# Ten of 22 chunks of masked products turned by VectorE in squares of 32, and several waits made narrower

### What is the reference?

```python
xn = layernorm(x)
s  = silu(xn @ w_gate.T)                 # branch a
_, idx = top_k(-abs(s), I // 2)          # per token: the 1376 smallest in size
s[rows, idx] = 0.0
s  = (s * (xn @ w_up.T)) @ w_down.T
y  = (silu(xn @ W_gate.T) * (xn @ W_up.T)) @ W_down.T   # branch b
x  = x + s * silu(y)
```

### What does the change do?

TensorE now turns the first 12 chunks of the masked products. VectorE turns the last ten, in 64 transposes per block, each of 32 partitions by 10 (for the last columns 9) squares of 32x32, eight after each of the first eight low parts of the down projection of a, from `prods` straight into `hid_a`, without PSUM. ScalarE waits for the last of them ahead of the split of chunk 12. The other parts: the splits of chunks 0 to 2 come after copies 6 and 7 and after all copies; the last two chunks of a down projection wait each for its own weights and split; the last of the output sums moves behind the next block's low parts of x; ScalarE's wait for the staged stores moves from ahead of the search to the first silus of branch b; the staged tiles are handled one tile earlier, and ahead of that tile's own split; GpSimd starts its first low part only after the normalisation, and its first one of w_down a only after the last low part of branch b's hidden chunks.

```diff
--- before.py
+++ after.py
@@ -54,7 +54,11 @@
 ROUNDS_AT = (0, 1, 3, 4)
 CHECK_AT = 5
 MASKS_AT = (7, 10, 13, 16)
-EARLY = 9
+
+
+TURN_PE = 12
+SQUARE = 32
+SQUARES_STEP = 8
 LOOP4 = NJ // 4 - 1
 OUT_POOL = 3
 assert TILES % RING == 0 and B0 % RING == 0 and BD0 % RING == 0 and AD0 % RING == 2
@@ -94,8 +98,8 @@
 
 def stage_at(m):
 
-    s = (m - 4) // 2
-    return s if m % 2 == 0 and 0 <= s < NJ else None
+    s = (m - 3) // 2
+    return s if m % 2 == 1 and 0 <= s < NJ else None
 
 
 def width(m):
@@ -216,6 +220,7 @@
         turned = sem("turned")
         ha_even = sem("ha_even")
         ha_odd = sem("ha_odd")
+        ha_squares = sem("ha_squares")
         ad_mm = sem("ad_mm")
         ad_free = sem("ad_free")
         out_ready = sem("out_ready")
@@ -315,8 +320,8 @@
                         spill(m - 2)
                     elif b == 1 and m < 2:
                         spill(TILES - 2 + m)
-                    if b == 0 and stage_at(m - 2) is not None:
-                        spill_stage(stage_at(m - 2))
+                    if b == 0 and stage_at(m - 1) is not None:
+                        spill_stage(stage_at(m - 1))
                     if b == 0 and stage_at(m + 2) is not None:
                         load_stage(stage_at(m + 2))
                     between(b, m)
@@ -355,11 +360,11 @@
                     ins.then_inc(tiles_done, 1)
 
                 def down_last(m, hid_n, at, mm):
-                    weights(m)
-                    weights(m + 1)
-                    pe.wait_ge(hid_lo, hid_n + 2)
                     for t in range(NT):
-                        for j in (NJ - 2, NJ - 1):
+                        for n, j in enumerate((NJ - 2, NJ - 1)):
+                            if t == 0:
+                                weights(m + n)
+                                pe.wait_ge(hid_lo, hid_n + n + 1)
                             ins = down_tile(t, (at + j) % RING, j % RING, last=(j == NJ - 1))
                             if t == NT - 1:
                                 ins.then_inc(tiles_done, 1)
@@ -452,21 +457,18 @@
                 down_rest(BD0, 0, bd_mm)
 
                 pe.wait_ge(masked, b * NT + NT)
-                for j in range(NJ):
+                for j in range(TURN_PE):
                     if j < 8:
                         pe.wait_ge(g_ready, b * NT + (j // 2 + 1))
-                    elif j < NJ - 1:
-                        pe.wait_ge((ha_even, ha_odd)[j % 2], b * (NJ // 2) + (j - 8) // 2 + 1)
-                    if j == NJ - 2:
-                        pe.wait_ge(ha_odd, b * (NJ // 2) + (j - 7) // 2 + 1)
-                    rows = P if j < NJ - 1 else TAIL
+                    else:
+                        pe.wait_ge((ha_even, ha_odd)[j % 2], b * (TURN_PE // 2) + (j - 8) // 2 + 1)
                     for t in range(NT):
-                        ins = pe.transpose(ps[0:rows, j % 8, t * P:(t + 1) * P], prods[:, t, j * P:j * P + rows], ident[:, :])
+                        ins = pe.transpose(ps[:, j % 8, t * P:(t + 1) * P], prods[:, t, j * P:(j + 1) * P], ident[:, :])
                     ins.then_inc(turned, 1)
 
                 def after_turn(t):
-                    turns = (NJ - 1 - 2 * t) // 8 * 4 + t + 1
-                    return [(ha_even, b * (NJ // 2) + turns), (ha_odd, b * (NJ // 2) + turns)]
+                    turns = (TURN_PE - 1 - 2 * t) // 8 * 4 + t + 1
+                    return [(ha_even, b * (TURN_PE // 2) + turns), (ha_odd, b * (TURN_PE // 2) + turns)]
 
                 down(AD0, b * (2 * NJ) + NJ, AD0 % RING, 0, 0, True, (3, 0, 1, 2), after_turn)
                 down_rest(AD0, NJ, ad_mm)
@@ -527,17 +529,17 @@
                     elif done == B0 - 1:
                         for t in range(NT):
                             silu_a(NS, t, REST)
-                    hi(b, m)
                     if first_block and stage_at(m) is not None:
                         hi_stage(stage_at(m))
-
-                if first_block:
-                    for q in range(STAGES):
-                        act.wait_ge(stage_spilled[q], 16 * len(range(q, NJ, STAGES)))
+                    hi(b, m)
+
                 act.wait_ge(stored, b * (16 * NT) + 16)
 
                 def silu_b(i, c, rows=P, tiles=1):
                     act.wait_ge(tiles_done, b * TILES + i * (2 * PAIRS) + (B0 + 2 * c + tiles + RING))
+                    if first_block and i < STAGES and c == 0:
+
+                        act.wait_ge(stage_spilled[i], 16 * len(range(i, NJ, STAGES)))
                     act.activation(hid_b[0:rows, i * PAIRS + c, :], ps[0:rows, 2 * c, :], ACT.Silu).then_inc(b_silu, 1)
 
                 def group(i):
@@ -589,23 +591,27 @@
                         act.wait_ge(tiles_done, b * TILES + (AD0 + RING))
                     act.activation(silu_g[:, t, :], ps[:, 2 * t:2 * t + 2, :], ACT.Silu).then_inc(g_ready, 1)
 
-                for j in range(1, NJ, 2):
-                    act.wait_ge(turned, b * NJ + (j + 1))
-                    rows = P if j < NJ - 1 else TAIL
-                    act.activation(hid_a[0:rows, j, :], ps[0:rows, j % 8, :], ACT.Copy).then_inc(ha_odd, 1)
-                    c = (j - EARLY) // 4
-                    if j >= EARLY and (j - EARLY) % 4 == 0 and c < AHEAD:
-                        act.wait_ge((ha_even, ha_odd)[c % 2], b * (NJ // 2) + (c // 2 + 1))
-                        hid_split(c, hid_a[:, c, :])
-
-                act.wait_ge(ha_even, b * (NJ // 2) + NJ // 2)
-                act.wait_ge(ha_odd, b * (NJ // 2) + NJ // 2)
+                def split_turned(c):
+                    act.wait_ge((ha_even, ha_odd)[c % 2], b * (TURN_PE // 2) + (c // 2 + 1))
+                    hid_split(c, hid_a[:, c, :])
+
+                for j in range(1, TURN_PE, 2):
+                    act.wait_ge(turned, b * TURN_PE + (j + 1))
+                    act.activation(hid_a[:, j, :], ps[:, j % 8, :], ACT.Copy).then_inc(ha_odd, 1)
+                    if j == 7:
+                        split_turned(0)
+                for c in range(1, AHEAD):
+                    split_turned(c)
+                act.wait_ge(ha_even, (b + 1) * (TURN_PE // 2))
+                act.wait_ge(ha_odd, (b + 1) * (TURN_PE // 2))
                 hi(b, AD0 + AHEAD - 1)
                 for j in range(NJ):
                     if j < NJ - 1:
                         hi(b, AD0 + j + AHEAD)
                     if j + AHEAD < NJ:
                         act.wait_ge(tiles_done, b * TILES + (AD0 + j + 1 + RING))
+                        if j + AHEAD >= TURN_PE:
+                            act.wait_ge(ha_squares, b + 1)
                         hid_split((j + AHEAD) % RING, hid_a[:, j + AHEAD, :], P if j + AHEAD < NJ - 1 else TAIL)
                 if b < NB - 1:
                     for m in range(AHEAD - 1):
@@ -642,10 +648,16 @@
 
             for b in range(NB):
                 for m in range(TILES):
+                    if b == 0 and m == 0:
+
+                        pool.wait_ge(xn_normed, 2 * NT)
+                    elif b == 0 and m == AD0:
+
+                        pool.wait_ge(hid_lo, NJ)
+                    if b == 0 and stage_at(m) is not None:
+                        low_stage(stage_at(m))
                     if is_split(b, m) and (b == 0 or m >= AHEAD - 1):
                         low(b, m)
-                    if b == 0 and stage_at(m) is not None:
-                        low_stage(stage_at(m))
                 if b < NB - 1:
                     for m in range(AHEAD - 1):
                         low(b + 1, m)
@@ -710,6 +722,12 @@
 
             ROUND_STEPS = DVE_ROWS + 3
             CHECK_STEPS = ACT_ROWS + 2
+
+            def last_outputs(b):
+                for t in range(OUT_POOL, NT):
+                    dve.wait_ge(xres_landed[t], b * 16 + 16)
+                    dve.wait_ge(ad_free, b * NT + (NT + t + 1))
+                    dve.tensor_tensor(x_res[:, t, :], x_res[:, t, :], silu_g[:, t, :], ALU.add).then_inc(out_last, 1)
 
             def run(b, last_block):
                 def search_round(n):
@@ -741,6 +759,9 @@
                     dve.wait_ge(xn_hi, b * KC + (k + 1))
                     dve.tensor_tensor(xnT[:, 1, k, :], ps[:, k, :], xnT[:, 0, k, :].bitcast(F32), ALU.subtract).then_inc(xn_ready, 1)
 
+                if b > 0:
+                    last_outputs(b - 1)
+
                 def prod_keys(s, wide):
                     cols = slice(s * SLAB, s * SLAB + wide)
 
@@ -842,15 +863,31 @@
 
                 dve.wait_ge(masked, b * NT + NT)
 
-                for j in range(0, NJ, 2):
-                    dve.wait_ge(turned, b * NJ + (j + 1))
+                for j in range(0, TURN_PE, 2):
+                    dve.wait_ge(turned, b * TURN_PE + (j + 1))
                     dve.tensor_copy(hid_a[:, j, :], ps[:, j % 8, :]).then_inc(ha_even, 1)
-                    c = (j - EARLY - 1) // 4
-                    if j > EARLY and (j - EARLY - 1) % 4 == 0 and c < AHEAD:
```

(25 more changed lines are left out.)

### Where does the old version spend its time?

One profiled execution on the slowest core, in us unless ns is written; L12 is line 12 of the kernel. 1 busy time (PEld: TensorE's weight loads), 2 busy tenths in 40 slices (PEclk: granted clock), 3 DMA queues, 4 the chain that ended last, 5 costly groups with the idle time before them and its releaser, 6 DMA issues.

```text
span 2933.9 us, 31449 instructions
## 1 busy us (share of the span) xinstructions
PE 2880.4 (98%) x12992; PEld 2399.9 (82%) x12992; DVE 1563.3 (53%) x1824; ACT 1234.1 (42%) x1246; POOL 658.3 (22%) x282
## 2 busy tenths in 40 slices
PE   7998999999999999999999999999999999999999
PEld 6887788888788888888888888888888888888887
DVE  3223878864412387795141258879322117787821
ACT  3334887432222366642122246663212225666220
POOL 4664343014544200000044410000005440000000
PEclk9999999999999999999999999999999999999999
DMA  5666887559523455555632345555553325555554
GB/s 194 238 235 253 276 280 273 214 179 342 191 96 96 147 187 198 188 197 187 230 129 94 99 158 197 189 196 191 211 200 120 100 91 182 192 193 194 192 196 171
DMA packets 99887, 549.96 MB, mean 187 GB/s; under 512 B 10977, under 2 KB 10977, under 8 KB 52961
## 3 DMA queue, kind: packets, MB, share of 16 engines
q1 hardware_dynamic: 99808, 548.97, 53.3%
HBM read 449.31 MB, written 99.61 MB: 187 GB/s over the span
## 4 chain that ended last, share of the span: by engine, by line
PE 90%; DVE 4%; ACT 2%; DMA 2%; issue 1%; POOL 0%; SPq 0%; DVEq 0%; POOLq 0%; ACTq 0%
PE ps L344 29%; PE ps L399 11%; PE ps L400 11%; PE ps L402 11%; PE ps L424 9%; PE ps L426 9%; PE ps L425 9%; PE ps L464 1%; ACT signs L502 1%; DMA w_raw<-w_b 1%; DVE ranks L812 1%; POOL w_split L634 0%; ACT w_split L486 0%; DVE prods L827 0%; DVE ranks L721 0%
## 5 line engine op out<-in xcount | busy, mean ns | idle before, releaser
L634 POOL TENSOR_TENSOR w_split<-w_raw,w_split 128x1024 fp32r<-128x1024 f32 (+1 forms) x242 | 574.0, 2374 | 1784.2 <-ACT w_split L486 1699.0
L344 PE MATMUL ps<-w_split,hid_ring 128*128 128x512 f32 x4160 | 946.0, 389 | 7.4 <-DVE hid_ring L735 7.4
L344 PEld LDWEIGHTS ps<-w_split,hid_ring 128*128 128x128 f32 x4160 | 780.2, 188 | 170.9 <-issue 9.4
L721 DVE TENSOR_SCALAR_CACHE_REDUCE ranks<-key_buf,cand 128x2752 int16<-128x2752 f32 x248 | 762.8, 3076 | 5.4
L502 ACT ACTIVATE signs<-key_buf,cand 128x2752 bf16<-128x2752 f32 x248 | 642.2, 2589 | 204.0 <-DVE cand L730 181.5
L486 ACT ACTIVATE w_split<-w_raw 128x1024 fp32r<-128x1024 f32 (+1 forms) x242 | 251.8, 1043 | 713.3 <-DMA w_raw<-w_a 554.0
L424 PE MATMUL ps<-xnT,w_split 128*128 128x512 f32 x1376 | 537.7, 391 | 13.8 <-POOL w_split L634 13.8
L399 PE MATMUL ps<-w_split,xnT 128*128 128x512 f32 (+1 forms) x1408 | 542.3, 385 | 5.4 <-DVE xnT L742 5.4
L400 PE MATMUL ps<-w_split,xnT 128*128 128x512 f32 (+1 forms) x1408 | 541.5, 385 | 0.0
L425 PE MATMUL ps<-xnT,w_split 128*128 128x512 f32 x1376 | 537.1, 390 | 0.0
L426 PE MATMUL ps<-xnT,w_split 128*128 128x512 f32 x1376 | 536.9, 390 | 0.0
(11 more groups left out here) (68 smaller groups left out, 1175.3 us busy)
## 6 DMA issues: line engine op xcount, KB each, us to landing
w_split<-split SPq DMA_DIRECT2D x280, 1024.0 KB, 4.8
w_raw<-w_a SPq DMA_DIRECT2D x160, 512.0 KB, 3.5
split<-w_split SPq DMA_DIRECT2D x64, 1024.0 KB, 7.3
split<-w_stage SPq DMA_DIRECT2D x22, 1024.0 KB, 6.4
w_raw<-w_b SPq DMA_DIRECT2D x42, 512.0 KB, 5.5
w_stage_raw<-wd_b SPq DMA_DIRECT2D x22, 512.0 KB, 7.2
w_raw<-wd_a SPq DMA_DIRECT2D x22, 512.0 KB, 5.4
prods<-x SPq DMA_DIRECT2D x16, 512.0 KB, 5.8
```

Source lines behind the costliest of these rows:

```text
L344: ins = pe.matmul(ps[:, 2 * t + half, :], h, w[:, half * TB:(half + 1) * TB], start=(first and n == 0), stop=(last and n == 1))
L634: pool.tensor_tensor(w_lo[q][:, 0:w], w_raw[q][:, 0:w], w_hi[q][:, 0:w].bitcast(F32), ALU.subtract).then_inc(lo_ready, 1)
L721: dve.tensor_scalar(ranks[:, :], keys[:, t, :], cand_f[:, t:t + 1], 0.0, ALU.is_lt, ALU.add, accum_out=counts[:, t:t + 1]).then_inc(sel_st ...
```

### What were the times without the change?

| | |
|---|---|
| time, median of 3 runs | 2933.51 us (2931.72 to 2939.37) |
| the profiled execution: own time, span | 2936.07 us, 2933.9 us |
| granted TensorE clock over the span | 0.997 |
| TensorE matmul busy | 2880.4 us, 98% |
| VectorE busy | 1563.3 us, 53% |
| ScalarE busy | 1234.1 us, 42% |
| GpSimd busy | 658.3 us, 22% |
| low part of a hidden chunk by VectorE, 128x512, block 1 | 0.69 us each |
| transposes of masked products (L464) | 352, of 270 to 273 ns each, overlapping |

### What was predicted before the run?

TensorE was taken to bound the kernel, busy for 98% of the span; 16.5 (turn) + 7 (late search) + 6 (last two chunks) + 4.5 (block ends) + 4.5 (start) = 38.5 us less, so 2895 us, range 2887 to 2909.

### What happened to the run time?

New time over old: 0.9831, so faster.

The changed kernel takes 2883.95 us, median of 4 runs (2883.35 to 2886.77), against 2932.76 us (2931.72 to 2939.37) for the kernel before on the same chip: ratio 0.9831, 95% interval [0.9814, 0.9848], 48.8 us less.

The account below looks back on a forecast made before the run.

Parts of the forecast that it names:

- The turn: Turn of the masked products: forty transposes per block leave TensorE, 17.5 us in four blocks, put at 16.5 us after waiting.
- The price of a square: VectorE's transposes in the down projection of a: perhaps 0.45 us per 320 elements per lane, eight plus low part 4.3 us.
- the way to a slower kernel: Down projection: squares at 1.0 us make TensorE wait 13 us per block, about 2947 us; slower given 0.04.
- a lead of 14 us in the ring: Down projection: hidden chunks ready ahead, 14 us that eight slow squares could use up before TensorE waits.
- The late search in the first block: First block: TensorE waits 13.8 us for GpSimd's low parts after ScalarE's staged-store wait; waiting per chunk wins 7 us.
- The block ends: Three block ends: moving the last output sum, 2.31 us each, uncovers a 5.4 us wait for normalised chunks; wins 4.5 us.
- The last two chunks: Down projections: separate split waits ahead of the last two chunks win most of 7.4 us, say 6 us.
- The start: Kernel start: two or three 2.28 us steps shrink to 0.16 us, 6 us, less GpSimd's later low parts; 4.5 us taken.

### Why the forecast had the direction and most steps, and fell short of the gain

The forecast was 2895 us with a range of 2887 to 2909 us; the kernel took 2883.95 us, 3 us below the range and 48.8 us less than before, where 38.5 us less were forecast. The cause of the gain is in two parts: TensorE has less to do, and its idle times are nearly gone. The divided turn alone made the kernel 16.3 us faster (2917.91 against 2934.17 us, ratio 0.9945, interval 0.9929 to 0.9962). The other two thirds come from the waits; by the profiles of before and after they are 14.8 us in the first block's gate and up products of branch b, 7.8 us behind the block ends, 7.4 us in the down projections of b, 5.6 us at the start and about 1 us in the down projection of a. These two profiled executions are 52.3 us apart, 13.8 us more than the forecast's sum, and 7.8 of the 13.8 us lie in the first of these items.

**The turn: right.** 16.5 us were forecast, from 40 transposes per block at 0.109 us each; the turn of the masked products went from 38.2 to 22.5 us over four blocks, 15.7 us. TensorE stood still for about 0.2 us per block ahead of the first down products, until just after the first chunk's low part, so nearly nothing was given back.

**The price of a square: right.** 0.45 us was forecast for 320 elements per lane, scaled from a multiply of 2752 elements in 3.02 us; 0.48 us is the median of 256 and eight in a row take 3.97 to 4.00 us. With the 0.69 us low part that is 4.7 us of a chunk's 5.4 us, so the way to a slower kernel, squares of 1.0 us that outlast a lead of 14 us in the ring, did not come. TensorE waited for no hidden chunk behind the first ones, and no run shows the size of that lead. The Trainium skill, "VectorE: DVE Perf Modes", section "The three transpose paths", says of VectorE's transpose that it makes 32x32 blocks only; the program here moves each square to its place by the access pattern, in one instruction per row of squares, and the trace has each as 32x320 elements, ten such blocks.

**The late search in the first block: mechanism right, size wrong, and this is the main miss.** ScalarE waited for the last staged store before it could start the search, its splits of weights queued behind, and TensorE waited for GpSimd's low parts. The search began 16.2 us into the stage before and 2.0 us into it after. 7 us were forecast for the removal of that wait; the stage went from 253.8 to 239.0 us, 14.8 us. The chain of the kernel before at this place, and the wait of TensorE that came of it:

```profile
267.13 9.29 DMA split<-w_stage
276.49 2.69 ACT signs L502 x2
285.32 0.80 PE L424 MATMUL ps<-xnT,w_split 128*128 128x512 f32 x1 [8.47 <-POOL w_split L634]
```

Two things were left out. First, more of the idle time fell: it went from 13.8 to 3.5 us, 10.3 us, as the smaller waits that followed the 8.5 us one went or shrank too. Second, the other 4.5 us are not idle time at all, so no row of waits shows them: behind the waits products ran at half the clock, 12 under way in 4.9 us where it was at 0.50 throughout. With both edits of this stage put back into the changed kernel, the stage took 251.6 us, 12.6 us more: 9.4 us idle, 3.2 us in longer products. The part of the clock is the uncertain one: with the turn alone changed, where the wait is still there and was 10.1 us long, the stage took 252.7 us, of which 2.1 us more than in the changed kernel are longer products. So the same late search cost 2.1, 3.2 and 4.5 us of clock in three kernels, one trace each, and no run shows what sets its size. Two stretches of the trace with both edits put back, in the wait and behind it (busy PE, PEld, DVE, ACT, POOL, then the granted clock):

```profile
278.00:281.00 3.00, 0.00 (x0) 0.00 (x0) 2.90 (x5) 3.00 (x2) 2.11 (x1) 0.50 0.00 0
284.00:290.00 6.00, 6.00 (x22) 4.79 (x21) 5.86 (x10) 5.95 (x7) 2.40 (x1) 0.76 0.63 218
```

TensorE was idle and the clock at 0.50, which is 1.2 of 2.4 GHz; it was at that level for part of the next stretch too, with 22 products under way in 6 us where the changed kernel had 28 in the same 6 us, at a full clock. The Trainium skill, "TensorE: Matmul & The Clock Gate", section "What's actually happening", says that "the default state is throttled, and activity releases the throttle"; these stretches agree.

**Which edit did it.** Two edits act there. ScalarE's wait for the staged stores put back ahead of the search, alone, left the stage at 240.5 us, with the search 5.4 us into it; the staged tiles handled one tile later, alone, left it at 239.7 us, with the search at 2.4 us. With neither undone it was 239.0 us, and with both the search began at 16.7 us. Each edit is nearly enough alone; the gain belongs to the pair, and undoing one at a time would have called both worthless.

**The block ends: too small a size.** 4.5 us were forecast for moving the last output sum, put at 2.31 us at each of three block ends; in the kernel before it took 3.10, 2.31 and 2.35 us. With the change the turns of x went from 16.4 to 10.2 us, and the first products of block 1 no longer ran 1.6 us longer at a clock of 0.65 in the mean of 4.9 us. That is 7.8 us. The sum put back into the changed kernel cost 4.7 us in these stages, about the forecast, with the clock full. Another 1.4 us are in the turn of block 1, where the sum took 3.10 us in the kernel before and 1.33 us when it was put back; which edit shortened it was not separated, though with GpSimd's waits taken out this turn grew by 1.2 us. The last 1.6 us, of clock, are not owed to the wait that went: with the turn alone changed, the sum took 3.21 us and TensorE waited 2.43 us, more than the 2.33 us of the kernel before, and the clock stayed at 1.00, with the products of block 1 at 234.5 us as in the changed kernel. No run shows what decides whether the clock falls there.

**The last two chunks: near.** 6 us were forecast, of a measured wait of 7.4 us; the down projections of b became 7.4 us shorter, and one wait for both chunks, put back, made the kernel 6.4 us slower (2890.37 us), 5.5 us of it in these four stages. The other 2 us are not the work of this edit alone: the kernel before waited 3.1 us in the first of them, and with GpSimd's waits taken out that stage took 120.0 us instead of 117.9 us.

**The start: near.** 4.5 us were forecast, 5.6 us came. The three small steps of the normalisation that took 2.2 to 2.3 us each take 0.16 us once GpSimd waits. With GpSimd's two new waits taken out, the turn of x began at 20.7 us instead of 14.4 us, the first product came at 25.7 us instead of 20.2 us, and the kernel took 2894.25 us, 10.3 us more. That the steps wait for GpSimd and not for their own results is seen from the trace: the steps right before GpSimd's first low part take 0.16 us, those beside it 2.2 us. The Trainium skill, "SBUF — State Buffer", section "Terms", calls the ports that VectorE and GpSimd arbitrate for exclusive and held for a full instruction, "the loser fully blocks"; three steps of 2.2 to 2.3 us beside three low parts of 2.3 us agree.

### What carries over to other kernels?

A row of waits gives a lower bound of what an idle time of the bounding engine costs: read the granted clock of the stretch behind it too, and add what the products took too long there; that addition is not the same in every kernel with the same wait. When two edits can each start the same work in time, undo them together before calling either useless. Work taken from the bounding engine is worth its share of that engine's pitch only as long as the engine that gets it fits into the time of a chunk, here 4.7 of 5.4 us.

### What did the runs show of the hardware that was not expected?

- The clock falls behind some short idles and not behind others. In the kernel before it was at 0.50 for some products behind waits of 1.84 us and 8.47 us, and 0.65 in the mean behind one of 2.33 us; with the turn alone changed it stayed at 1.00 behind one of 2.43 us at the same place. Behind one of 3.1 us it stayed at 1.00 in the kernel before (40 products in 9.35 us) and fell with the turn alone changed (10.74 us). So the length of such an idle did not decide it: an idle of two or three microseconds cost its length, and sometimes 1.4 to 1.6 us more. Two of the waits in the kernel before:

```profile
323.36 0.50 PE L424 MATMUL ps<-xnT,w_split 128*128 128x512 f32 x1 [1.84 <-POOL w_split L634]
770.10 0.47 PE L399 MATMUL ps<-w_split,xnT 128*128 128x512 f32 x1 [2.33 <-DVE xnT L742]
```

- VectorE's transposes of squares, which read one tensor, took 3.97 to 4.00 us for eight, both with GpSimd idle and with up to 2.1 us of GpSimd's work beside them, while its subtraction of two SBUF tensors went from 0.69 us to as much as 2.46 us beside GpSimd. The Trainium skill, "GPSIMD Engine Reference", section "Specifications", names contention with VectorE's instructions in a 2-port mode or with two SBUF inputs, and the subtraction agrees. In block 0 of the changed kernel (start us, us, instruction):

```profile
628.65 2.39 POOL L640 TENSOR_TENSOR w_split<-w_raw,w_split 128x1024 fp32r<-128x1024 f32 x1 [4.19 <-ACT w_split L488]
629.13 2.46 DVE L756 TENSOR_TENSOR hid_ring<-key_buf,hid_ring 128x512 fp32r<-128x512 f32 x1 [0.22 <-ACT hid_ring L496]
631.62 3.99 DVE L883 STREAM_TRANSPOSE key_buf<-prods 32x320 f32<-32x320 f32 x8
634.80 2.40 POOL L640 TENSOR_TENSOR w_split<-w_raw,w_split 128x1024 fp32r<-128x1024 f32 x1 [3.76 <-ACT w_split L488]
```
